# Head steps of a recommendation tower moved one slot toward the end of their block

### What is the reference?

```python
# 2048 samples, 26 embedding tables with rows of 64
e = stack([tbl_f[ids[:, f]] for f in range(26)], axis=1)
x = layer_norm(dense @ Wd.T)                       # 128
y = layer_norm(einsum('bnd,ed->bne', e, Ws))
y = layer_norm(einsum('bne,pn->bep', y, Wsi))      # 32 projections
T = concatenate([x[:, None, :], swapaxes(y, 1, 2)], axis=1)   # 33 items of 128
Z = einsum('bnd,bmd->bnm', T, T)
z = layer_norm(Z[:, tril_i, tril_j] @ Wl.T)[:, :384]          # 528 pairs -> 512, 384 kept
h = maximum(concatenate([z, dense], axis=1) @ W_top1 + b_top1, 0)
h = maximum(h @ W_top2 + b_top2, 0)
y = h @ W_top3
```

### What was edited?

In the tables of TensorE, ScalarE and VectorE every step of the head stands one slot sooner relative to its block's end (slot 3 becomes slot 2, and slot 0 of the block after becomes slot 3), and some move from the late to the early table. ScalarE and VectorE split Wl into its high and low parts one slot sooner (slots 3 and 4, 4 and 5 in place of 4 and 5, 5 and 6). VectorE's packed_low_f is cut into two steps of its own, and each piece of the o products waits for one of them: piece 0 (nine products, steps 0 to 2 of five) for the first, piece 1 for the second. The first h1 products also wait until the sums of x are read.

```diff
--- before.py
+++ after.py
@@ -506,8 +506,8 @@
 
             def o_mm(i, o, piece):
 
+                pe.wait_ge(packed_low, 4 * i + (2 * o + piece + 1))
                 if piece == 0:
-                    pe.wait_ge(packed_low, 4 * i + 2 * o + 2)
                     wait(pe, zn_done, 2 * i + o)
                     last = isinstance(i, int) and 2 * i + o == BLOCKS - 1
                     wait(pe, yo_copied, BLOCKS - 1 if last else 2 * i + (o - 1))
@@ -530,6 +530,8 @@
                 if c == 0:
                     wait(pe, h2_relu, 2 * i + o)
                     pe.wait_ge(head_in[o % 2], 32 * i + 32 * (o // 2 + 1))
+                    if isinstance(i, int) and 2 * i + o == 0:
+                        pe.wait_ge(xs_done, X_CHUNKS)
                 elif c > 1:
                     pe.wait_ge(h1_relu, 8 * i + (4 * o + c - 1))
                 for n in range(Z_CH + D_CH):
@@ -582,10 +584,10 @@
                 nc.tensor.matmul(x_proj[64:65, :], ones_sb[:, 0:1], x_t[:, c * X_CHUNK:(c + 1) * X_CHUNK],
                                  start=True, stop=True).then_inc(xs_pe, 1)
 
-            head_early = {2: [(2, lambda i, o: h1_mm(i, o, 0))], 3: [(2, lambda i, o: h1_mm(i, o, 2))],
-                          0: [(3, lambda i, o: h1_mm(i, o, 3))], 1: [(3, h2_mm)]}
-            head_late = {3: [(1, lambda i, o: o_mm(i, o, 0))], 0: [(2, lambda i, o: o_mm(i, o, 1))], 1: [(2, z_turn)],
-                         2: [(2, lambda i, o: h1_mm(i, o, 1)), (3, yo_mm)]}
+            head_early = {1: [(2, lambda i, o: h1_mm(i, o, 0))], 2: [(2, lambda i, o: h1_mm(i, o, 2))],
+                          3: [(2, lambda i, o: h1_mm(i, o, 3))], 0: [(3, h2_mm)]}
+            head_late = {2: [(1, lambda i, o: o_mm(i, o, 0))], 3: [(1, lambda i, o: o_mm(i, o, 1))], 0: [(2, z_turn)],
+                         1: [(2, lambda i, o: h1_mm(i, o, 1)), (3, yo_mm)]}
 
             def prepare_slot(t):
 
@@ -756,11 +758,11 @@
                                      ACT.Copy).then_inc(yo_copied, 1)
 
 
-            head_early = {1: [(2, o_square)], 2: [(2, z_put)],
-                          3: [(1, lambda i, o: packed_high_f(i, o, 1)), (2, lambda i, o: h1_act(i, o, 1)), (3, yo_copy)]}
-            head_late = {2: [(1, lambda i, o: packed_high_f(i, o, 0)), (2, lambda i, o: h1_act(i, o, 0))],
-                         3: [(0, sum_put_f), (2, lambda i, o: h1_act(i, o, 2))],
-                         0: [(3, lambda i, o: h1_act(i, o, 3))], 1: [(3, h2_act)]}
+            head_early = {0: [(2, o_square)], 1: [(2, z_put)],
+                          2: [(2, lambda i, o: h1_act(i, o, 1)), (3, yo_copy), (1, lambda i, o: packed_high_f(i, o, 0))]}
+            head_late = {1: [(2, lambda i, o: h1_act(i, o, 0))],
+                         2: [(1, lambda i, o: packed_high_f(i, o, 1)), (2, lambda i, o: h1_act(i, o, 2))],
+                         3: [(0, sum_put_f), (2, lambda i, o: h1_act(i, o, 3))], 0: [(3, h2_act)]}
 
             def prepare_slot(t):
                 if t in x_slots:
@@ -781,9 +783,12 @@
                         ins = nc.scalar.activation(wl_sb[:, st, :], wl_sb[:, st, :], ACT.Copy,
                                                    scale=fac[:, st:st + 1])
                     ins.then_inc(wl_scaled, 1)
-                elif t in (4, 5):
-                    act.wait_ge(wl_prep, 6)
-                    nc.scalar.activation(wl_h[:, halves[t - 4], :], wl_sb[:, halves[t - 4], :],
+                elif t in (3, 4):
+                    if t == 3:
+                        act.wait_ge(wl_scaled, 1)
+                    else:
+                        act.wait_ge(wl_prep, 6)
+                    nc.scalar.activation(wl_h[:, halves[t - 3], :], wl_sb[:, halves[t - 3], :],
                                          ACT.Copy).then_inc(wl_act, 1)
 
             def body(i, par):
@@ -893,11 +898,11 @@
                 V.tensor_tensor(items[par][:, :, 1:1 + PROJ], y_ps[:].rearrange("p a (b q) -> p (a b) q", q=PROJ),
                                 y_inv[:].unsqueeze(2).to_broadcast([P, UNIT, PROJ]), ALU.mult).then_inc(items_done, 1)
 
-            def packed_low_f(i, o):
-                for part, steps in enumerate((slice(0, 3), slice(3, STEPS))):
-                    dve.wait_ge(packed_high, 4 * i + (2 * o + part + 1))
-                    V.tensor_tensor(packed_l[:, steps, :], packed[:, steps, :], packed_h[:, steps, :].bitcast(fp32),
-                                    ALU.subtract).then_inc(packed_low, 1)
+            def packed_low_f(i, o, part):
+                steps = (slice(0, 3), slice(3, STEPS))[part]
+                dve.wait_ge(packed_high, 4 * i + (2 * o + part + 1))
+                V.tensor_tensor(packed_l[:, steps, :], packed[:, steps, :], packed_h[:, steps, :].bitcast(fp32),
+                                ALU.subtract).then_inc(packed_low, 1)
 
             def o_scale(i, o):
                 dve.wait_ge(o_stdd, 2 * i + (o + 1))
@@ -925,7 +930,8 @@
                                 ALU.mult).then_inc(x_nrm, 1)
 
 
-            head_early = {3: [(1, packed_low_f)], 1: [(2, o_scale)]}
+            head_early = {2: [(1, lambda i, o: packed_low_f(i, o, 0))], 3: [(1, lambda i, o: packed_low_f(i, o, 1))],
+                          0: [(2, o_scale)]}
             head_late = {}
 
             def prepare_slot(t):
@@ -959,12 +965,12 @@
                     V.tensor_copy(wl_sb[ROW_SUM:ROW_SUM + 1, LAST, :], x_coef).then_inc(wl_prep, 1)
                     V.tensor_scalar(wl_sb[ROW_ONE:ROW_ONE + 1, LAST, :], const, float(E_DIM) / 2.0, None,
                                     ALU.mult).then_inc(wl_prep, 1)
-                elif t in (5, 6):
+                elif t in (4, 5):
                     if t == 5:
                         dve.wait_ge(wl_pe, 4)
                         V.tensor_tensor(b1f[:], o_ps[:, 0:4], b1_sb[:], ALU.add).then_inc(wl_prep, 1)
-                    half = halves[t - 5]
-                    dve.wait_ge(wl_act, t - 4)
+                    half = halves[t - 4]
+                    dve.wait_ge(wl_act, t - 3)
                     V.tensor_tensor(wl_l[:, half, :], wl_sb[:, half, :], wl_h[:, half, :].bitcast(fp32),
                                     ALU.subtract).then_inc(wl_prep, 1)
                 elif t == 7:
```

### What did one profiled run look like?

The page is one execution under the profiler, slowest core; times in us unless marked ns, Lnnn a source line. Parts: engine busy times, 40 slices in busy tenths (PEclk is TensorE's granted clock), DMA queues, the critical chain, the costliest instruction groups (busy, mean ns, idle before and its releaser), DMA issues.

```text
span 600.1 us, 18235 instructions
## 1 busy us (share of the span) xinstructions
PE 525.4 (88%) x7507; PEld 405.3 (68%) x7507; DVE 353.7 (59%) x583; ACT 298.3 (50%) x704; POOL 403.5 (67%) x420
## 2 busy tenths in 40 slices
PE   1567988889898989898969999998989989899986
PEld 1436566667676768676747877776867777677765
DVE  6537678866566657566535767674666656565300
ACT  1224746554555546555524656554645545555422
POOL 5777777777777777777777777777777777750000
PEclk9767989999899989999987999998999989899988
DMA  7512152323224151424232142424142423213210
GB/s 217 169 26 64 26 118 37 66 57 65 59 43 81 27 95 26 87 38 82 42 68 58 29 84 37 88 37 93 31 81 42 75 48 66 59 31 59 40 31 1
DMA packets 118184, 37.18 MB, mean 62 GB/s; under 512 B 99154, under 2 KB 110034, under 8 KB 117842
## 3 DMA queue, kind: packets, MB, share of 16 engines
q1 hardware_dynamic: 104498, 22.30, 18.0%
q0 software_dynamic: 13312, 13.66, 12.7%
q10 hardware_dynamic: 288, 0.01, 0.0%
HBM read 27.01 MB, written 8.92 MB: 60 GB/s over the span
## 4 chain that ended last, share of the span: by engine, by line
POOL 47%; PE 30%; issue 16%; DVE 2%; DMA 2%; ACT 2%; ACTq 0%
POOL rows L423 47%; PE head_ps L540 6%; PE head_ps L518 5%; PE u_ps L475 4%; PE y_ps L492 3%; PE z_ps L503 3%; PE front_ps L451 2%; PE head_ps L548 2%; PE front_ps L443 2%; PE y_ps L489 1%; DMA rows<-in_table,idx_all 1%; DVE items L893 1%; PE head_ps L555 1%; DVE y_sum L886 1%; PE head_ps L525 0%
## 5 line engine op out<-in xcount | busy, mean ns | idle before, releaser
L423 POOL DMA_INDIRECT rows<-in_table,idx_all x416 | 403.3, 970 | 131.6 <-issue 125.3
L886 DVE TENSOR_REDUCE y_sum<-y_sq 128x32 f32<-128x1024 f32 x64 | 77.9, 1216 | 28.3 <-ACT y_sq L700 28.0
L475 PE MATMUL u_ps<-pat,rows_n 128*64 128x192 f32 (+4 forms) x1024 | 87.9, 318 | 0.0
L443 PEld LDWEIGHTS front_ps<-eye_sb,rows 128*128 128x128 f32 x208 | 23.6, 151 | 89.2 <-DMA rows<-in_table,idx_all 60.4
L475 PEld LDWEIGHTS u_ps<-pat,rows_n 128*64 128x64 f32 x1024 | 74.7, 146 | 12.8 <-issue 11.0
L893 DVE TENSOR_TENSOR items<-y_ps,y_inv 128x1024 f32<-128x1024 f32 x64 | 78.4, 1225 | 2.7
L700 ACT ACTIVATE y_sq<-y_ps 128x1024 f32<-128x1024 f32 x64 | 65.4, 1021 | 26.6 <-PE y_ps L492 26.6
L712 ACT ACTIVATE pair_mem<-z_ps 128x272 f32<-128x272 f32 x64 | 41.1, 642 | 69.0 <-PE z_ps L503 69.0
L443 PE MATMUL front_ps<-eye_sb,rows 128*128 128x128 f32 x208 | 40.0, 309 | 38.3 <-DMA rows<-in_table,idx_all 34.1
L492 PE MATMUL y_ps<-u_sb,ws_g 64*128 64x512 f32 x256 | 69.4, 603 | 1.2 <-issue 1.2
L876 DVE RECIPROCAL row_inv<-row_std 128x8 f32<-128x8 f32 (+1 forms) x64 | 12.4, 194 | 90.3 <-ACT row_std L683 90.3
(11 more groups left out here) (120 smaller groups left out, 687.6 us busy)
## 6 DMA issues: line engine op xcount, KB each, us to landing
spill<-pair_mem SPq DMA_DIRECT2D x64, 136.0 KB
rows<-in_table,idx_all POOLq DMA_INDIRECT x416
dense_mem<-in_dense SPq DMA_DIRECT2D x4, 512.0 KB, 4.6
dense_sb<-in_dense SPq DMA_DIRECT2D x32, 64.0 KB
packed<-spill SPq DMA_DIRECT2D x64, 30.0 KB
head_mem<-in_wl SPq DMA_DIRECT2D x1, 1280.0 KB
w_sb<-in_w SPq DMA_DIRECT2D x1, 1280.0 KB
packed<-spill SPq DMA_DIRECT2D x16, 54.0 KB
```

What stands on the lines that cost most here:

```text
L423: pool.indirect_dma_start(rows[h][:, t, :], None, table, bass.IndirectOffsetOnAxis(ap=idx_all[:, at:at + 1], axis=0)).then_inc(gathered[h] ...
L443: ins = nc.tensor.transpose(front_ps[:, m * P:(m + 1) * P], src, eye_sb[:])
L475: ins = nc.tensor.matmul(u_ps[64 * x:64 * x + 64, (lo - b0) * PROJ:(hi - b0) * PROJ], rows_n[:, ch * CHUNK_TILES + t, :], pat[:, t, lo - t ...
L886: V.tensor_reduce(out=y_sum[:], in_=y_sq[:], axis=AX, op=ALU.add).then_inc(y_summed, 1)
```

### How long did it take before?

| what | value |
|---|---|
| median of 3 runs | 599.3 us (597.52 to 600.5) |
| profiled execution, its own time | 601.88 us |
| span of the profile | 600.1 us |
| busy: PE, PEld, DVE, ACT, POOL | 88%, 68%, 59%, 50%, 67% |
| granted TensorE clock, mean | 0.949 |
| chain that ended last, by engine | POOL 47%, PE 30%, issue 16%, DVE 2%, DMA 2%, ACT 2% |
| last gather issued | 534.43 us |
| y products of slots 60, 61, 62, 63 begin | 537.31, 544.34, 550.89, 557.33 us |
| z products of slot 63, the last, begin | 563.06 us |

### Faster or slower?

The edit saved 0.6% of the run time.

The changed kernel takes 595.87 us (median of 17 runs, 592.76 to 598.48), the kernel before 599.3 us in the same rounds. The ratio is 0.994, with a 95% interval of 0.9917 to 0.9964: 3.4 us less, with 2.2 to 5.0 us inside the interval.

The account below looks back on a forecast made before the run. The prediction took GpSimd's gathers to set nearly the whole run, so only the end could move: 0.8 us from the last split's earlier start plus 0.45 from the shorter wait, 1.25 of 599.3, gave 598.0 us, range 595.8 to 600.2.

Parts of the forecast that it names:

- That the gathers set the run, so that the head's slots inside the passes are worth nothing: Inside the passes, head products run one slot sooner in time that mostly waits for gathers; only the end can move.
- That slots 60 to 63 pass no faster: After the last gather, each slot holds about as much head work before and after, some 2.5 to 3.5 us.
- That ScalarE would stall for the repack at the top of the last slot 2: Strongest way to a slower kernel: ScalarE stalls ahead of its square; with a lower clock about 601 us; slower: 0.07.
- how late the last repack lands: Block 15's last reload, issued by 575.39, lands about 2.45 us later at 577.8, so only 0.8 of 2.7 us is gained.
- The three-step wait, 0.45: At the last o products: waiting for three steps instead of five saves about half of packed_l's 0.90 us, 0.45 us.
- A longer idle time of TensorE at a lower clock: Before the last o products, TensorE idles longer at a lower granted clock; with ScalarE's stall about 601 us; slower: 0.07.

Follow-up runs that it names:

- half dose: The changed kernel with the second piece of block 14's o products (1.43 us) put back behind the last z products: 598.51 us, ratio 0.9989 to before.

### Why was the forecast right in mechanism and short in size?

The measured outcome, 595.87 us for 599.3, has one main cause: 2.7 us of TensorE work (ten h1 products and six o products of earlier blocks) no longer stand between the last z products and the last block's head, and 2.06 us of them are gained before the last block's repack, its way through HBM, becomes the limit. In the kernel before, the split of the last block's packed tile into high and low parts began 15.61 us after the last z products; in the changed kernel 13.55. With only the order of the end put back it was 15.61 again and the time 598.66 us, a ratio of 0.9997 (0.997 to 1.0023) to before; with only the end in the new order it was 13.53 and the time 597.22, a ratio of 0.9966 (0.9945 to 0.9987).

- **That the gathers set the run, so that the head's slots inside the passes are worth nothing: right.** GpSimd issued the last gather at 534.43 before and 533.74 after. Everything of the change except the order at the end gave no measurable gain (ratio 0.9997, 0.997 to 1.0023). The reason given, that TensorE mostly waits for gathers there, was too strong: between 60 and 530 us it waited for gathered rows 24.4 us before and 24.5 after, and part of the chain of before ran over TensorE.
- **That slots 60 to 63 pass no faster: right as a sum in this pair of traces.** From the y products of slot 60 to the last z products it is 25.75 us before and 25.77 after. Underneath there are two terms: slots 60 and 61 became 0.51 shorter, slot 62 became 0.53 longer. In three other kernels with the new order at the end the sum was 25.40, 26.13 and 26.89, so an execution can pay up to 1.1 us here.
- **That ScalarE would stall for the repack at the top of the last slot 2: right, and too highly priced as a way to a slower kernel.** It waited till a landing at 550.68 and its square began at 551.83; the slot took 6.97 us in place of 6.44, and 6.59 to 8.02 in three other kernels with this order. No run isolated this wait.
- **The step that failed: how late the last repack lands.** The prediction let the landing take 2.45 us behind the last reload's issue, at 577.8, and so allowed 0.8 of the 2.7 us. That lag was read from the block's four stores of 136 KB each to HBM, during which the DMA engines were still 75% busy (567.35 to 569.80 in the trace of before). The last reload brings 16 KB into SBUF: in the changed trace the last one, begun at 574.25, landed 1.70 us later at 575.95, 1.27 behind the end of its issue; in two other kernels with the new order it took 1.62 and 1.79. By this lag the repack of before had landed at about 576.66 (its last issue began at 574.96), an estimate, and the split stood 2.0 us behind it at 578.67. The allowance should have been 2.0; measured were 2.06. The Trainium skill, "DMA: Bandwidth & Descriptors", section "Anatomy of one DMA — SWDGE (gpsimd) path", says of GpSimd's DMAs that their fixed cost is mostly the receipt from the target memory, and quotes that the delay can be surprisingly long "especially when the write target is HBM". These DMAs are SyncE's, and the trace has the same order: 2.89 and 3.26 us for the two last groups of stores to HBM in the changed kernel's chain, 1.68 and 1.70 for the reloads. But the stores also carry more bytes, and no run tells the share of the target from that of the size.
- **The three-step wait, 0.45: right in kind, 0.33 measured.** From the split to the first o product it is 1.49 and 1.17 us in the two traces; with the wait for all five steps put back for the last block alone it was 1.50. VectorE's part for three of the five steps takes 0.57 of the 0.90 us, so 0.33 is left and not half.
- **A longer idle time of TensorE at a lower clock: not borne out.** The time ahead of the o products became a little shorter (idle 1.70 and 1.56 us), and they ran at full clock in the changed trace, at 0.57 for the first 3.64 us in that of before. This gave the pair of traces 1.55 us that are not the change's: the kernel with only the end in the new order had them at 0.54 for most of their time, the kernel with the old order at the end at 1.00. Where TensorE did idle longer, 3.06 us ahead of the last z products in the kernel with the six o products put behind them, the clock was 0.50 and these products took 1.5 us more. The Trainium skill, "TensorE: Matmul & The Clock Gate", section "Part 1: The HAM clock gate (the "warmup" mystery)", says that how many matmuls of one kernel run at the lower clock at its start varies from run to run. The six traces, each of another kernel, show such a variation near the end: the stretch takes 3.77 us in two and 5.25 to 5.32 in four.

With the landing rightly sized the sum is 2.0 + 0.33, about 2.3 us or a ratio of 0.996, inside the measured interval of 0.9917 to 0.9964 though near its upper end, and close to the 2.45 us that the traces show when the two stretches of varying clock are left out. The median's 3.4 us hold another 1.0 that no run explains; the interval is wide enough for it to be chance, and the kernel with only the end changed gained 2.0. The clock over whole executions gives about 0.3 of it, an estimate from how the time goes with the clock within the kernel before (about 1.8 us for 0.01): its mean is 0.956 before and 0.957 after. The predicted 598.0 erred by 2.1 us, of which the landing is 1.2. By it the chance for a gain over 0.5% was put too low, since 2.3 us of mechanism stand close to that bound (3.0 us) and the executions scatter by 5.7 us; that the median passed it is in part luck.

What stays open: whether the repack alone sets the split now. In the changed kernel the output copy of block 14 ends at 575.89 and the reload lands at 575.95, so two paths end within 0.1 us, and a further move of TensorE's work would most likely gain nothing; it was not tried.

### What carries over to other kernels?

In a kernel that a long stream of gathers bounds, look for the work that stands behind the last of them: moving steps across that point gains their full time, down to the next path that ends there, while the same move in the steady part gained nothing measurable here. Price that next path with the lag of a DMA of the same direction and size: from the start of its issue to its landing the last of four stores of 136 KB to HBM took 2.9 to 4.7 us here, the last reload of 16 KB into SBUF 1.6 to 1.8. A half dose is added to the path that it lies on, not to the one that sets the time after the change. Before a difference of two traces is credited to a change, set aside the stretches in which the granted clock differs, and see whether a kernel without the change shows both values.

### What did the runs show of the hardware that was not expected?

The fifteen o products behind 1.4 to 1.9 us of idle time took 3.77 us in two traces and 5.25 to 5.32 in four, with a granted clock of 1.00 throughout or of about 0.5 for some 3 us of them. An idle time of 1.36 us stood ahead of them in one trace of either sort, and neither the order of the head nor the length of the wait decided which. In the one slot where TensorE was idle for 3.06 us, the next products ran at 0.50, and the pairwise products of a slot, which took 0.77 us at full clock, took 1.14. Much of the scatter of the executions goes with their mean granted clock: 0.946 in four executions of the kernel before that took 600.85 to 602.01 us, 0.966 and 0.971 in two that took 597.11 and 596.17.

In all six traces TensorE stood idle once, at the start of the y products of a slot between 305 and 312 us, for 3.8 to 4.1 us with no wait that the profile shows, while GpSimd went on with its gathers; in two of the traces a second such time of 1.2 and 2.1 us followed. What causes it is open.
